# The product of spread values and keys, split over three engines in the recurrent layers

**Profile.** One profiled execution on the slowest core, in us unless ns is written; L12 is line 12 of the kernel. 1 busy time (PEld: TensorE's weight loads), 2 busy tenths in 40 slices (PEclk: granted clock), 3 DMA queues, 4 the chain that ended last, 5 costly groups with the idle time before them and its releaser, 6 DMA issues.

```text
span 2177.4 us, 35355 instructions
## 1 busy us (share of the span) xinstructions
PE 1937.1 (89%) x11576; PEld 1511.0 (69%) x11576; DVE 1458.0 (67%) x3322; ACT 1019.3 (47%) x2198; POOL 633.3 (29%) x1134
## 2 busy tenths in 40 slices
PE   7888888887977797778999999998799999999969
PEld 4656565655435433547888898887688988888856
DVE  4848484822596459655887788887477888877850
ACT  3747474731301320144555555555355555555531
POOL 2515151500042004211334334332143343343220
PEclk9999999999997899878999999999799999999989
DMA  4000000012001100110000000000000000000010
GB/s 186 9 15 0 14 0 0 0 39 96 0 0 39 39 0 1 39 60 16 13 21 19 7 19 19 12 10 13 17 21 8 20 19 12 19 19 7 3 39 20
DMA packets 17950, 48.65 MB, mean 22 GB/s; under 512 B 2132, under 2 KB 8407, under 8 KB 15959
## 3 DMA queue, kind: packets, MB, share of 16 engines
q1 hardware_dynamic: 17880, 47.74, 6.6%
HBM read 46.68 MB, written 1.05 MB: 22 GB/s over the span
## 4 chain that ended last, share of the span: by engine, by line
PE 49%; DVE 5%; issue 3%; ACT 2%; POOL 0%; DVEq 0%; ACTq 0%
PE psum L778 38%; PE psum L815 4%; PE psum L488 1%; PE psum L480 1%; ACT arena L1446 1%; DVE a_probs_low L1220 1%; DVE small L1169 1%; PE psum L467 1%; PE psum L596 0%; PE psum L879 0%; PE psum L735 0%; DVE x_by_token L1194 0%; DVE arena L951 0%; PE psum L902 0%; PE psum L605 0%
## 5 line engine op out<-in xcount | busy, mean ns | idle before, releaser
L1541 POOL TENSOR_TENSOR arena<-arena,small 128x32 f32<-128x32 f32 x256 | 61.8, 241 | 701.9 <-DVE small L1181 701.9
L1446 ACT ACTIVATE arena<-psum,small 128x512 f32<-128x512 f32 x256 | 175.8, 687 | 131.6 <-DVE small L1175 129.3
L778 PE MATMUL psum<-a_probs_high,a_values_high 128*128 128x256 f32 x512 | 147.1, 287 | 36.3 <-issue 21.6
L1220 DVE TENSOR_TENSOR a_probs_low<-psum,a_probs_high 128x512 fp32r<-128x512 f32 x256 | 176.1, 688 | 1.6 <-ACT a_probs_high L1470 1.6
L1169 DVE TENSOR_REDUCE small<-psum 128x1 f32<-128x512 f32 x256 | 174.2, 680 | 3.7 <-PE psum L778 3.7
L1542 POOL TENSOR_SCALAR arena<-arena,small 128x480 f32<-128x480 f32 x256 | 171.8, 671 | 0.0
L1437 ACT ACTIVATE a_keys_high<-psum,arena 128x512 fp32r<-128x512 f32 x128 | 88.3, 690 | 161.2 <-PE psum L778 161.2
L815 PE MATMUL psum<-selections,arena 128*128 128x128 f32 x1024 | 154.7, 274 | 0.0
L1638 POOL TENSOR_TENSOR arena<-arena 128x1024 f32<-128x1024 f32 x32 | 70.0, 2188 | 286.9 <-DVE arena L1095 286.9
L1470 ACT ACTIVATE a_probs_high<-psum 128x512 fp32r<-128x512 f32 x256 | 151.9, 593 | 3.0 <-PE psum L815 1.5
L1340 ACT ACTIVATE arena<-psum,small 128x768 f32<-128x768 f32 x128 | 115.6, 903 | 65.3 <-DVE small L1003 65.0
(11 more groups left out here) (225 smaller groups left out, 5351.0 us busy)
## 6 DMA issues: line engine op xcount, KB each, us to landing
arena<-in_wp SPq DMA_DIRECT2D x32, 257.0 KB, 2.6
arena<-in_w SPq DMA_DIRECT2D x4, 1024.0 KB, 6.3
ctx_by_channel<-in_wqt SPq DMA_DIRECT2D x2, 2048.0 KB, 11.2
ctx_by_channel<-in_wof SPq DMA_DIRECT2D x2, 2048.0 KB, 8.4
arena<-in_wo SPq DMA_DIRECT2D x32, 128.0 KB, 2.0
arena<-in_wv SPq DMA_DIRECT2D x16, 256.0 KB, 2.7
rwkv_weights<-in_rw SPq DMA_DIRECT2D x1, 3040.0 KB, 20.5
arena<-in_rw SPq DMA_DIRECT2D x1, 3040.0 KB, 9.9
```

The source lines that it names most:

```text
L778: ins = mm(out, x[u], y[v], start=k == 0 and j == 0, stop=k == len(lhsTs) - 1 and j == len(PARTS) - 1)
L1220: dve.tensor_tensor(PT3[n // 2 % 2][1][:, :, cols], PS[:, T_BANKS[n % 2], :].rearrange("p (k n) -> p k n", k=KT3), PT3[n // 2 % 2][0][:, : ...
L1446: A(P3[:, n % 4, :], PS[:, n % 2, :], ACT.Exp, bias=small(1, n, p), scale=SCALE3, accum_out=small(2, n, p)).then_inc(a_exp, 1)
```

**Old kernel.**

- Time, median of 3 runs: 2188.52 us (2183.76 to 2189.13)
- Span of the profiled execution: 2177.4 us
- Mean granted clock of TensorE: 0.960
- PE busy: 1937.1 us (89%)
- DVE busy: 1458.0 us (67%)
- ACT busy: 1019.3 us (47%)
- POOL busy: 633.3 us (29%)
- Scan, line 1095: 32 times, min 2300, median 3148, max 3191 ns
- Scans of both layers: starts from 603.1 to 890.3 us
- POOL product, line 1638: 32 times, median 2189 ns, 128 x 1024
- DVE product, line 1087: 16 in the first layer, mean 1211 ns, 128 x 1024

**Reference program.**

```python
def step(s, rkvw):
    r_t, k_t, v_t, w_t = rkvw
    a = k_t[:, :, :, None] * v_t[:, :, None, :]
    out = jnp.einsum('bhk,bhkd->bhd', r_t, u * a + s)
    return (a + w_t[:, :, :, None] * s, out)
_, outs = jax.lax.scan(step, s0, xs)
```

**Modification.** The first 512 of the 1024 columns of the product go another way: ACT copies the first PSUM bank to SBUF (into `Z`, unused in this stretch), and POOL multiplies the copy by the keys. DVE multiplies the second 512 columns as before. POOL makes the first halves of steps 0 and 1 ahead of the loop, and that of step `it + 2` behind its product of the states of step `it`.

```diff
-                    dve.tensor_tensor(AE[it % 2][:, :, 1:TX], flat(4 + 2 * (it % 2), N).rearrange("p (b t) -> p b t", b=B),
-                                      KC[:, ct, :].rearrange("p (b t) -> p b t", b=B), ALU.mult).then_inc(r_ae, 1)
+                    dve.tensor_tensor(AE[it % 2][:, 2:B, 1:TX], PS[:, 5 + 2 * (it % 2), :].rearrange("p (b t) -> p b t", b=2),
+                                      KC[:, ct, HALF:N].rearrange("p (b t) -> p b t", b=2), ALU.mult).then_inc(r_ae, 1)
                     chain.wait(n)
                     dve.wait_ge(r_ae, 16 * r + it + 1)
+                    dve.wait_ge(r_aep, 16 * r + it + 1)
...
+                def spread_out(it):
+                    act.wait_ge(r_rep, 16 * r + it + 1)
+                    if it >= 2:
+                        act.wait_ge(r_aep, 16 * r + it - 1)
+                    A(SPREAD[it % 2], PS[:, 4 + 2 * (it % 2), :], ACT.Copy).then_inc(r_sp, 1)
...
+                    def first_products(it):
+                        pool.wait_ge(r_sp, 16 * r + it + 1)
+                        if it >= 2:
+                            pool.wait_ge(r_se, 16 * r + it - 1)
+                        pool.tensor_tensor(AE[it % 2][:, 0:2, 1:TX], SPREAD[it % 2].rearrange("p (b t) -> p b t", b=2),
+                                           KC[:, it // S8, 0:HALF].rearrange("p (b t) -> p b t", b=2), ALU.mult).then_inc(r_aep, 1)
+
+                    pool.wait_ge(r_uev, 11 * r + 9)
+                    first_products(0)
+                    first_products(1)
                     for it in range(CT * S8):
...
                         pool.tensor_tensor(RS[it % 2].rearrange("p (b t) -> p b t", b=B), SE[it % 2][:, :, 0:T],
                                            RC[:, ct, :].rearrange("p (b t) -> p b t", b=B), ALU.mult).then_inc(r_rs, 1)
+                        if it + 2 < CT * S8:
+                            first_products(it + 2)
```

More of the change, by code:

```diff
@@ L219, in build @@
     RS = [XX[:, k, :] for k in range(2)]
+    SPREAD = [Z[:, k, 0:HALF] for k in range(2)]
     BON = c1(CT * N, "p (c n) -> p c n", c=CT)
@@ L299, in build @@
     r_xkr, r_kk, r_kk2, r_rr, r_rrd, r_kv, r_x2 = (sem(f"r_{x}") for x in ("xkr", "kk", "kk2", "rr", "rrd", "ffn_v", "x2"))
+    r_sp, r_aep = sem("r_spread_copied"), sem("r_k_by_v_first")
     r_we0, r_sel, r_vh, r_vl = sem("r_we0"), sem("r_spread_sel"), sem("r_v_high"), sem("r_v_low")
@@ L692, in spread @@
                         pe.wait_ge(r_ae, 16 * r + it - 1)
+                        pe.wait_ge(r_sp, 16 * r + it - 1)
                     for half in range(2):
@@ L720, in rwkv @@
                         pe.wait_ge(r_ae, 16 * r + 16)
+                        pe.wait_ge(r_sp, 16 * r + 16)
                     for half in range(2):
@@ L1386, in rwkv @@
                     A(GC[:, ct, :], unit(9 + ct), ACT.Silu).then_inc(r_uev, 1)
+                def spread_out(it):
[3 more added lines that the diff above has]
+                    A(SPREAD[it % 2], PS[:, 4 + 2 * (it % 2), :], ACT.Copy).then_inc(r_sp, 1)
+                for it in range(10):
+                    spread_out(it)
                 for ct in range(CT):
+                    if ct:
+                        for it in range(10, CT * S8):
+                            spread_out(it)
                     act.wait_ge(r_red, 16 * r + 8 * ct + 8)
@@ L1629, in _ @@
                     ins.then_inc(r_we0, 1)
+                    def first_products(it):
[7 more added lines that the diff above has]
+                    first_products(1)
                     for it in range(CT * S8):
                         ct = it // S8
-                        if it == 0:
-                            pool.wait_ge(r_uev, 11 * r + 9)
                         pool.wait_ge(r_se, 16 * r + it + 1)
```

**Outcome.** Slower: a run takes 1.0% more time than it did.

| | before | changed |
|---|---|---|
| Median of the timed runs | 2186.14 us (4 runs, 2181.2 to 2189.13) | 2207.71 us (4 runs, 2207.29 to 2209.88) |
| Ratio, changed to before | | 1.0103, 95% interval 1.0078 to 1.0128 |
| Profiled execution: time and span | span 2177.4 us | 2208.05 us, span 2206.2 us |
| First to sixteenth scan, layers 1 and 2 | 65.58 and 65.58 us | 79.25 and 79.22 us |
| One step in the steady part | 4.43 us | 5.37 us |

The kernel became slower by 21.6 us, 1.0%. The forecast was 2225 us, 36 us above the 2188.52 us from which it started; the time lies 0.3 us under the lower end of its range.

What follows compares the result with a forecast made beforehand. POOL's product, DVE's scan and POOL's new product were taken to follow one another, bounding each step at 5.6 us; 37 us over 32 steps, less about 1 us, gave 2188.5 + 36, about 2225 us, range 2208 to 2248 us.

Steps and rivals of the forecast that it cites:

- hand-over: In each recurrent step, passing between POOL's product and DVE's scan: some 0.1 us of the 4.43 us period.
- The scan is 2.30 us of work: DVE's scan in each step: 2.30 us with POOL idle; later ones take 0.86 us more, nearly still during POOL's product.
- Taking half of DVE's product away is worth nothing: DVE's 1.21 us product out of PSUM is off the path; halving saves about 0.6 us of DVE per step, worth nothing.
- The step was put at 5.6 us: Recurrent step: POOL's new product and the scan follow one another, so the period becomes about 4.43 + 1.15 = 5.6 us.
- The product was estimated at 1.18 us: POOL's new 512-column product: about 1.18 us, from 2.20 us at 1024 columns and 0.241 us at 32.
- The ends of the layers: Deduction at the ends from the 37 us that 32 steps add: about 1 us.
- TensorE's clock: Within the step loop, longer TensorE idling could drop its clock to 1.2 GHz, adding some 10 to 40 us.

Runs made afterwards that it cites:

- Second trace: Each kernel run once more, unchanged, for another trace: the changed kernel 2210.49 us against 2181.63 us for the kernel before, ratio 1.0128.

**Why the prediction was right in direction and too high in size.**

The forecast was 36 us more than the 2188.52 us it started from, 2225 us: the step from 4.43 to 5.6 us, 32 times, less 1 us. The timed runs gave 21.6 us more.

**The main cause: POOL's new product and DVE's scan didn't run together, and neither did POOL's old product (of the states) and the scan, so the three are done one after the other.** A step took 4.43 us before (2.19 product of the states, 2.14 scan, 0.1 hand-over) and 5.37 us after, where the new product of 512 columns stands between the end of the scan and the next product of the states, 1.06 us long. The 30 intervals from scan to scan in both layers make 27.3 us more than before (79.25 - 65.58 in one layer, 79.22 - 65.58 in the other). The way over ACT and POOL isn't the cause: with that product cut to 16 columns, and every copy and wait kept, a step fell back to 4.42 us; with all 1024 columns on POOL it rose to 6.44 us.

**The scan is 2.30 us of work, and the rest of its 3.15 us is waiting for POOL's product: right.** It was read from the first scan, with POOL idle, against 3.15 us for the others. It was right, too, that the scan and the new product would follow one another. In the changed kernel the first scan is again 2.30 us, the others 3.58: they start 0.74 us after the start of POOL's product of the states instead of 1.19 us, and wait as much longer. The Trainium skill, page SBUF — State Buffer, section "SBUF: two separate sides", states that VectorE and GpSimd share a pair of ports under an exclusive lock, held for a whole instruction, which touches a VectorE instruction with two SBUF inputs only against a GpSimd one that reads SBUF. The scan has two inputs in SBUF, the decays and the products. The trace agrees: with the new product replaced by a fill that reads nothing, the fill took 0.53 us beside the scan and the step 4.42 us.

**Taking half of DVE's product away is worth nothing, as it lies beside POOL's: right.** DVE's product has one input from PSUM and one from SBUF, and it took 1.21 us beside POOL's product and 1.22 us without it. With half of it taken away and nothing put in its place a step stayed at 4.42 us, and the scan showed 3.68 us in place of 3.15. The Trainium skill, page Perfetto Trace Analysis, section "Optimizing Scalar/DVE Operations", warns that moving work from DVE to GPSIMD might not help because of the port that they share; here it cost 0.94 us a step.

**The step was put at 5.6 us, and was 5.37: the term that was mis-sized.** It has two small parts. The product was estimated at 1.18 us, from POOL's times for 1024 and 32 columns. The first product of the changed kernel, with nothing ahead of it, took 1.28 us; behind a scan it cost 1.06. About 0.2 us of it thus passes while the product waits: a product of 16 columns took 0.22 us with nothing ahead of it, and ended 0.02 us after the scan where it stood behind one. And the hand-over of 0.1 us from the scan to the product of the states disappeared: POOL now starts that product straight behind the other (623.49, with the other's end at 623.52) and no longer waits for a semaphore. 4.43 - 0.10 + 1.06 = 5.39 us. The step was thus 0.94 us longer, not 1.15, which over the 28 full intervals is 5.9 us of the 8.7 us by which the forecast of 36 us was above the 27.3 us of the steps.

**The ends of the layers were put at 1 us, and that was too little.** The first scan of the first layer started 0.98 us later by the first traces, of which 0.42 us were there before the change acts; ACT's copy and POOL's product ahead of the first scan cost about 0.55 us. The forecast took the full price of a step 32 times, less that 1 us. The traces have it 28 times; the first interval of each layer, with no scan to wait for ahead of it, grew by 0.47 us only (3.59 to 4.06), and the last step of a layer has no new product behind it. That is the other 2.8 us. 28 x 0.94 + 2 x 0.47 = 27.3 us.

**TensorE's clock: the wrong place was feared.** The prediction gave 10 to 40 us for a fall to the lower level within the steps. The fall came, the mean granted clock there was 0.87 for 1.00, and cost the steps nothing in sight: they stayed between 5.34 and 5.40 us. They don't wait for PE; with the whole product on POOL the clock was 0.80 and 0.78 in the two layers, and the step was still the sum of POOL's two products and the scan.

**Outside the steps the forecast took no difference, and there were differences both ways.** Between the sixteenth and seventeenth scans the changed kernel took 152.9 us in both its traces, the kernel before 156.0 and 159.5; from the last scan to the cross-attention layers 70.4 against 74.0 us, in both traces of each. Those layers, together with the MLP behind them, took 1220 to 1221 us against 1213. Second trace against second trace: steps +27.2 us, between the layers -6.5, behind the second -3.6, the rest of the program +7.4, in all +24.5, the difference of the spans (2208.3 and 2183.8). First against first: +27.3, -3.2, -3.6, +7.2, and 1.0 ahead of the first scan, in all 28.8 with rounding. The timed difference was 21.6 us in one set of runs and 28.9 us in the other (ratio 1.0128, interval 1.0103 to 1.0153), on both sides of the 27.3 us of the steps, and the runs of the kernel before alone spread over 8 to 9 us in each set. So where the 5.7 us between 27.3 and 21.6 lie can't be told to the microsecond. In each of these stretches the longer trace has PE busy longer with the same matmuls at a lower mean clock: right behind the first layer's steps 31.0 us at 0.71 before and 28.5 us at 0.79 after, in both traces of each. That the length goes with the clock, whatever the change, is also seen between two traces of the unchanged kernel. Why the clock comes out better behind the steps and worse in the cross-attention layers of the changed kernel is open.

**What to carry to other kernels.**

Before moving work from DVE to POOL, look at what the DVE instruction next to it does: compare its duration with one that ran while POOL was idle (2.30 and 3.15 us here). If it is longer beside POOL, the two may be standing in line for one another. Here they were: the step was the sum of POOL's two products and the scan, what was put on POOL came on top, and what was taken from the DVE product with a PSUM source bought nothing. And count the stretches outside before trusting a difference of a few microseconds: two executions of one kernel lay 6.4 us apart with steps equal to 0.03 us in 65.6.

**What the runs showed of the hardware.**

- A copy of 128 x 4 elements on DVE, SBUF to SBUF, took 0.14 us, and 1.16 to 1.19 us while POOL's product of 512 columns was under way, 2.26 us beside one of 1024. It has one input only. The Trainium skill, page SBUF — State Buffer, section "Who interferes with whom", counts copies that can enter a 2-port mode among the instructions that take the shared pair. The trace agrees that a copy waits; which mode it ran in, no run here shows. It cost nothing in sight: POOL's two products and the scan fill the step without it (2.18 + 2.14 + 1.06 us).
- A product of POOL that waits for the scan shows the wait as its own duration: POOL's product of 16 columns shows 2.21 us, that of 512 columns 3.25 and of 1024 columns 4.35, each with about 2.1 us of standing behind the scan in it, and none of it shows as idle time. For 16 columns that is all but 0.02 us.
- Where both wait, they alternate: in the changed kernel POOL's second product began by the profile where the first one ended (620.27 and 620.32), yet the scan that had been waiting since 618.88 went first, in every step looked at.
